# Four PSUM banks for the weights' product, norms beside the k projection, three fp32 transposes for a pair instead of five

## The diff under test

- The blocks of the weights' product alternate between banks 0, 1 and banks 6, 7, so a block waits for the copy out of the block before the last instead of the last one.
- The steps c stand earlier: steps 2 to 5 beside tiles 3 to 9, steps 6 to 9 beside blocks 0, 2, 4, 6; the LoRA weights are prepared at block 1 instead of block 7.
- Tiles 6 to 8 are normalized between the six q\*k products, tiles 6 and 7 transposed beside the k projections, and the inputs 6 to 9 are loaded ahead of the alpha weights; input 2 is loaded by GpSimd's queue. The router's product of the first tiles uses banks 0, 6 and 7 in turn.
- The a and b sums share one tile (one transpose), and the exponential of bmp is written into rows 64 to 103 of bmp itself (one transpose); VectorE takes the a and b rows out in two copies.
- From step 10 on `w_exp` stands ahead of `decays` on ScalarE; the exponentials `epr` and `cwr` move from the even step into the odd step after it.

```diff
         def rm_bank(i):
-            return bank[0] if i < HEAD else bank[4] if i < L else bank[3]
+            if i < HEAD:
+                return bank[(0, 6, 0, 6, 0, 7)[i]]
+            return bank[4] if i < L else bank[3]
+
+        def vo_bank(kb, hf):
+            return bank[6 * (kb % 2) + hf]
...
         def schedule(n):
-            chain = {6: 2, 7: 3, 8: 4}
+            chain = {3: 2, 5: 3, 7: 4, 9: 5}
             for i in range(L):
                 yield i, None, chain.get(i)
-            chain = {2: 5, 3: 6, 5: 7, 6: 8, 7: 9}
+            chain = {0: 6, 2: 7, 4: 8, 6: 9}
             for kb in range(KCH):
                 yield None, kb, chain.get(kb)
...
         def ln_tile(i):
-            t = {1: 7, 3: 8, 5: 9, 7: 10, 8: 11}.get(i) if i < L else i + 2
+            t = {1: 9, 7: 10, 8: 11}.get(i) if i < L else i + 2
             return t if t is not None and t < NS else None
 
         def xT_tile(i):
-            t = {1: 6, 3: 7, 5: 8, 7: 9, 9: 10}.get(i) if i < L else i + 1
+            t = {0: 8, 2: 9, 9: 10}.get(i) if i < L else i + 1
...
-            for i in range(3, HEAD):
+            for i in range(2, HEAD):
                 load_x(i)
             load_w("wk", dwk, wk_h, 0)
             load_w("wk", dwk, wk_h, 1)
             e.memset(ones_h[:], 1.0).then_inc(s_const, 1)
-            e.memset(av2[:], 0.0).then_inc(s_const, 1)
-            e.memset(bq2[:], 0.0).then_inc(s_const, 1)
+            e.memset(ab2[:], 0.0).then_inc(s_const, 1)
+            for i in range(HEAD, L):
+                load_x(i)
             load_w("wal", dwal, wal_h, 0)
...
-            for i in range(HEAD, NXH):
+            for i in range(L, NXH):
...
-                if 2 <= i <= L:
+                if i == HEAD:
+                    e.wait_ge(s_lg, HEAD - 2)
+                if i == L:
+                    e.wait_ge(s_voa, KCH)
+                elif 2 <= i < L:
                     e.wait_ge(s_qsb, i - 1 if i < HEAD else i)
                 if i - L >= 1:
...
-                if 2 <= i <= L:
+                if i == HEAD:
+                    e.wait_ge(s_lg, HEAD)
+                if i == L:
+                    e.wait_ge(s_vod, KCH)
+                elif 2 <= i < L:
                     e.wait_ge(s_prod, i - 1 if i < HEAD else i)
...
-                if i > 0 and (i < L or i == NS - 1):
+                if 2 <= i < HEAD:
+                    e.wait_ge(s_lg, i - 1)
+                elif HEAD <= i < L or i == NS - 1:
                     e.wait_ge(s_lg, i)
...
                 for hf in range(2):
-                    if kb > 0:
-                        e.wait_ge((s_voa, s_vod)[hf], kb)
+
+                    if kb >= 2:
+                        e.wait_ge((s_voa, s_vod)[hf], kb - 1)
+                    elif kb == 1:
+                        e.wait_ge((s_qsb, s_prod)[hf], L)
                     elif hf == 0:
                         e.wait_ge(s_lg, HEAD)
                     else:
...
-                        ins = e.matmul(bank[hf][:],
+                        ins = e.matmul(vo_bank(kb, hf)[:],
                                        wv_h[:, m * 1024 + kb * 128:m * 1024 + (kb + 1) * 128],
                                        wo_h[:, m * 1024 + hf * 512:m * 1024 + (hf + 1) * 512],
                                        start=(m == 0), stop=(m == 7))
...
                 e.wait_ge(s_bq, 2 * p + 2)
+                e.wait_ge(s_av, 2 * p + 2)
                 bo = (p % RB) * 128
-                e.transpose(bank[2][:, 128:256], bq2[:, bo:bo + 128], idf[:])
-                e.wait_ge(s_av, 2 * p + 2)
-                e.transpose(bank[2][:, 0:128], av2[:, bo:bo + 128], idf[:]).then_inc(s_abT, 1)
+                e.transpose(bank[2][:, 256:384], ab2[:, bo:bo + 128], idf[:]).then_inc(s_abT, 1)
...
             def back(p):
 
-                e.wait_ge(s_ab, p + 1)
+                e.wait_ge(s_ab, 2 * p + 2)
                 if p > 0:
                     e.wait_ge(s_g, p)
                 e.wait_ge(s_bmp, p + 1)
+                e.wait_ge(s_ee, p + 1)
                 e.transpose(bank[2][:, 0:128], bmp[:], idf[:])
-                e.wait_ge(s_ee, p + 1)
-                e.transpose(bank[2][:, 128:256], eet[:], idf[:])
                 e.wait_ge(s_pz, p + 1)
-                e.transpose(bank[2][:, 256:384], pz[:], idf[:]).then_inc(s_bk, 1)
...
             for i in range(HEAD):
                 k(i)
+                if i in (2, 4):
+                    xT(HEAD + i // 2 - 1)
...
             def decays(p):
-                po = p % RP
-                e.wait_ge(s_ab, p + 1)
+                e.wait_ge(s_ab, 2 * p + 2)
...
                 else:
                     e.wait_ge(s_const, NCONST)
-                e.activation(out=eet[0:40, :], in_=bmp[0:40, :], func=AF.Exp,
+                e.activation(out=bmp[64:104, :], in_=bmp[0:40, :], func=AF.Exp,
                              bias=pt[:, 127:128]).then_inc(s_ee, 1)
-                if p >= RP:
-                    e.wait_ge(s_ncf, p - RP + 1)
-                for r in (0, 64):
-                    e.activation(out=epr[r:r + 40, po:po + 1], in_=pt[:, 127:128],
-                                 func=AF.Exp).then_inc(s_ep, 1)
                 e.wait_ge(s_zt, p + 1)
                 if p > 0:
                     e.wait_ge(s_pz, p)
                 zo = (p % 2) * 128
                 e.activation(out=lnz[:], in_=zt[:, zo:zo + 128], func=AF.Ln).then_inc(s_lnz, 1)
+
+            def carry_weights(p):
+                po = p % RP
+                if p >= RP:
+                    e.wait_ge(s_ncf, p - RP + 1)
+                e.wait_ge(s_pt, p + 1)
+                for r in (0, 64):
+                    e.activation(out=epr[r:r + 40, po:po + 1], in_=pt[:, 127:128],
+                                 func=AF.Exp).then_inc(s_ep, 1)
                 e.wait_ge(s_pz, p + 1)
                 if p >= RP:
                     e.wait_ge(s_s, 2 * (2 * (p - RP) + 1) + 2)
...
-            ln_rstd(HEAD)
+            ln_rstd(6)
+            xnt_out(6)
+            ln_rstd(7)
+            xnt_out(7)
+            ln_rstd(8)
...
                 if c is not None:
+                    if c >= L and 0 <= c - 6 < NS:
+                        w_exp(c - 6)
                     if c % 2 == 0 and 0 <= c // 2 - 1 < NP:
                         decays(c // 2 - 1)
                     if c % 2 == 1 and 0 <= (c - 3) // 2 < NP:
+                        carry_weights((c - 3) // 2)
                         gate_exp((c - 3) // 2)
-                    if 0 <= c - 6 < NS:
+                    if c < L and 0 <= c - 6 < NS:
                         w_exp(c - 6)
                 if j >= 0:
                     silu(j)
...
-                bo = (p % RB) * 128 + 32 * s
-                e.tensor_reduce(bq2[:, bo:bo + 8].unsqueeze(2),
+                bo = (p % RB) * 128 + 64 + 32 * s
+                e.tensor_reduce(ab2[:, bo:bo + 8].unsqueeze(2),
                                 qs(i).rearrange("p (h w) -> p h w", h=H),
                                 axis=AX.X, op=ALU.add).then_inc(s_bq, 1)
...
-                              bank[2][:, 0:384].rearrange("p (a n) -> p a n", a=3)[:, :, 0:40]).then_inc(s_bkc, 1)
+                              bank[2][:, 0:192].rearrange("p (a n) -> p a n", a=3)[:, :, 0:40]).then_inc(s_bkc, 1)
...
                 if p > 0:
                     e.wait_ge(s_ebt, p)
                     e.wait_ge(s_ep, 2 * p)
-                e.tensor_copy(absb[:], bank[2][0:40, 0:256]).then_inc(s_ab, 1)
-                e.wait_ge(s_ab, p + 1)
+                e.tensor_copy(absb[:, 0:128], bank[2][0:40, 256:384]).then_inc(s_ab, 1)
+                e.tensor_copy(absb[:, 128:256], bank[2][64:104, 256:384]).then_inc(s_ab, 1)
+                e.wait_ge(s_ab, 2 * p + 1)
                 e.tensor_tensor_scan(pt[:], absb[:, 0:128], absb[:, 0:128], 0.0, op0=ALU.add,
...
             wab_parts()
             for i in range(HEAD):
                 qk(i)
+                if i % 2 == 0:
+                    ln_stats(HEAD + i // 2)
+                else:
+                    norm(HEAD + i // 2)
+            for i in range(HEAD):
                 bq(i)
-            ln_stats(HEAD)
-            norm(HEAD)
...
-                if kb == KCH - 1:
+                if kb == 1:
                     lb_parts()
...
-            for i in range(3):
+            for i in range(2):
                 e.dma_start(xbuf(i), dx[rows(i)[0], rows(i)[1], :]).then_inc(s_xhead[i], 16)
```

More of the change, by code:

```diff
@@ L93, in build_nc @@
         area = sb("area", [128, 7 * D])
-        av2 = sb("av2", [128, RB * 128])
-        bq2 = sb("bq2", [128, RB * 128])
+        ab2 = sb("ab2", [128, RB * 128])
         absb = sb("absb", [40, 256])
@@ L102, in build_nc @@
         bmp = sb("bmp", [128, 128])
-        eet = sb("eet", [128, 128])
         pz = sb("pz", [128, 128])
@@ L215, in wait_w @@
             e.wait_ge(s_w[name][half], 16)
-        NCONST = 15
+        NCONST = 13
         def schedule(n):
-            chain = {6: 2, 7: 3, 8: 4}
+            chain = {3: 2, 5: 3, 7: 4, 9: 5}
```

(21 more changed lines are left out.)

## The program it belongs to

```python
xn = layernorm(x)                               # x: 16 x 2048 x 1024
q, k, v = xn @ W_q.T, xn @ W_k.T, xn @ W_v.T    # q, k: 8 heads of 64; v: 1024
b = (q * k).sum(-1) / 8                         # per token and head
a = -softplus(xn @ W_alpha_w.T + W_alpha_b).sum(-1)
# recurrence over tokens, per head, in the log domain:
ln_t  = logaddexp(a_t + ln_{t-1}, b_t)
num_t = exp(a_t) * num_{t-1} + exp(b_t) * v_t
y_t   = sum over heads of num_t / exp(ln_t)
s = y @ W_o.T
gating = softmax(xn @ router_w.T + router_b).astype(bf16)
g = silu(xn @ base_w.T + base_b + 2 * LoRA(xn, gating))   # 8 experts, rank 8
out = x + s * g
```

## The kernel as it stood

| | before |
|---|---|
| median of 3 runs | 581.12 us (580.66 to 582.02) |
| the profiled execution | 582.1 us, span 580.6 us on its slowest core (569.7 to 580.6 us) |
| TensorE matmul busy | 522.1 us, 90% of the span |
| VectorE, ScalarE, GpSimd busy | 394.4 us, 306.8 us, 249.1 us |
| granted TensorE clock, mean of the span | 0.968 on the slowest core, 0.968 to 0.988 on all |

### Its profile

How to read it: one execution, slowest core, us unless ns; L and a number is a source line. 1 busy time by engine, 2 the same in 40 slices (tenths; PEclk the granted TensorE clock), 3 DMA queues, 4 the chain that set the end, 5 groups by cost and what they waited for, 6 DMA issues and landing times.

```text
span 580.6 us, 10635 instructions; the slowest of 8 cores (569.7 to 580.6 us)
## 1 busy us (share of the span) xinstructions
PE 522.1 (90%) x2824; PEld 236.5 (41%) x2824; DVE 394.4 (68%) x739; ACT 306.8 (53%) x545; POOL 249.1 (43%) x200
## 2 busy tenths in 40 slices
PE   2797897958799999999999999999999999699996
PEld 1343343424244444444444444444444444244442
DVE  4765567346877777777777786868686657656534
ACT  2423444123376766656565656566666665656521
POOL 8100003145444444444455555555554545477232
PEclk9997899879799999999999999999999999989998
DMA  8999905721434344445445444444332323354331
GB/s 178 224 278 171 205 2 184 145 72 41 141 99 146 126 144 131 140 130 147 146 146 146 143 117 144 145 146 147 113 130 87 130 89 115 112 166 155 113 142 73
DMA packets 25570, 78.49 MB, mean 135 GB/s; under 512 B 7076, under 2 KB 7204, under 8 KB 24744
## 3 DMA queue, kind: packets, MB, share of 16 engines
q1 hardware_dynamic: 22488, 63.66, 34.8%
q0 software_dynamic: 3024, 14.16, 12.2%
HBM read 70.33 MB, written 16.91 MB: 150 GB/s over the span
## 4 chain that ended last, share of the span: by engine, by line
PE 59%; ACT 13%; DVE 13%; issue 11%; DMA 2%; DVEq 1%; ACTq 0%; SPq 0%
PE bank L458 17%; PE bank L368 16%; PE bank L475 13%; PE bank L435 4%; DVE pt L894 3%; DMA xb<-x 2%; ACT area L697 2%; ACT L604 2%; PE bank L507 2%; PE bank L480 2%; DVE pz L920 1%; ACT pzb L691 1%; PE bank L360 1%; ACT L697 1%; ACT al_sb L631 1%
## 5 line engine op out<-in xcount | busy, mean ns | idle before, releaser
L295 POOL TENSOR_TENSOR area<-area 128x1024 f32<-128x1024 f32 x31 | 73.0, 2356 | 205.9 <-DVE area L835 205.9
L458 PE MATMUL bank<-wvo_h,xnt_h 128*128 128x512 bf16 x512 | 122.2, 389 | 13.2 <-ACT al_sb L631 8.2
L475 PE MATMUL bank<-wb_h,xnt_h 128*128 128x512 bf16 x512 | 121.5, 380 | 0.0
L458 PEld LDWEIGHTS bank<-wvo_h,xnt_h 128*128 128x128 bf16 x512 | 49.5, 99 | 74.9 <-issue 25.9
L322 POOL TENSOR_TENSOR pzb<-pzb,bkc 128x1024 f32<-128x1024 f32 x32 | 75.3, 2353 | 10.5 <-DMA pzb<-pzs 10.5
L959 DVE TENSOR_TENSOR area<-bank,bbc 128x512 f32<-128x512 f32 x64 | 43.6, 682 | 44.5 <-PE bank L480 44.0
L475 PEld LDWEIGHTS bank<-wb_h,xnt_h 128*128 128x128 bf16 x512 | 48.5, 98 | 55.0 <-issue 0.8
L325 POOL TENSOR_SCALAR_AFFINE_SELECT pzb<-pzb 128x1024 f32<-128x1024 f32 x32 | 63.7, 1990 | 6.5 <-POOL pzb L322 6.5
L368 PE MATMUL bank<-wq_h,xnt_h 128*128 128x512 bf16 x256 | 62.6, 388 | 2.8 <-DMA wq_h<-wq 1.5
L368 PE MATMUL bank<-wal_h,xnt_h 128*128 128x512 bf16 x256 | 63.5, 393 | 0.0
L368 PE MATMUL bank<-wk_h,xnt_h 128*128 128x512 bf16 x256 | 59.7, 379 | 0.0
(11 more groups left out here) (130 smaller groups left out, 735.4 us busy)
## 6 DMA issues: line engine op xcount, KB each, us to landing
pzb<-pzs SPq DMA_DIRECT2D x32, 512.0 KB, 3.9
area<-x SPq DMA_DIRECT2D x32, 512.0 KB, 3.7
out<-area SPq DMA_DIRECT2D x31, 512.0 KB, 6.0
xb<-x SPq DMA_DIRECT2D x23, 512.0 KB, 5.6
wv_h<-wv POOLq DMA_DIRECT2D x2, 1024.0 KB, 31.1
wo_h<-wo POOLq DMA_DIRECT2D x2, 1024.0 KB, 32.2
wb_h<-wb POOLq DMA_DIRECT2D x2, 1024.0 KB, 12.2
pzb<-x POOLq DMA_DIRECT2D x3, 512.0 KB, 15.2
```

The lines of the kernel that those rows point to most:

```text
L295: e.tensor_tensor(xr(j), xr(j), tb(j), op=ALU.add).then_inc(s_o, 1)
L458: ins = e.matmul(bank[4 + hf][:], xnt(j, kk), wvo_h[:, co:co + 512], start=(kk == 0), stop=(kk == KCH - 1))
L475: e.matmul(bank[6 + hf][:], xnt(j, kk), wb_h[:, co:co + 512], start=(kk == 0), stop=False)
```

## On the chip

New time over old: 0.9536, so faster.

The changed kernel took 554.6 us (554.43 to 555.24 in its undisturbed executions) against 581.6 us before (four runs; the 581.12 above is of three): ratio 0.9536, 95% interval [0.9506, 0.9566], or 27 us faster. Two of four timed executions of the changed kernel had one die at a lower clock (608 and 631 us); they are left out on both sides, as in all comparisons here.

A forecast was written before the change was run, and what follows sets the result against it. TensorE was taken to bound the steady loop, with waits for copies and chains in head and product. About 24 us there plus net 6 us in the loop gave 30 us saved: 551 us, range 541 to 562.

The forecast's parts named there:

- head, product, the two tiles behind it and their clock: Head and weights' product: waits of 9.5, 4.2 and 4 us removed plus 6 us of clock, about 24 us saved.
- the loop was forecast at 6: Steady loop: 3 us from transposes and 6 us from alpha's exponential, less 3 us for the second copy, net 6 us.
- The product's wait of 9.5 us: Weights' product: TensorE's wait for ScalarE's copy of the last block, 9.5 us, should go.
- The 4.2 us of the gates' wait for `bkc`: Just behind the product: 4.2 us of wait should go, where LoRA preparation stood ahead of that copy on VectorE.
- The head: 4 us saved: Head: of 17.3 us waiting for normalized inputs and 2.8 us for the router's sums, 4 us saved.
- The clock: 6 us back: Head and product: clock falls after gaps, 3.4 us lost per 20 us stretch, 6.8 in two; 6 us back.
- The transposes, 3 us saved: Steady loop: two transposes fewer a pair, at most 8.8 us of busy time; overlapping, so counted as 3 us saved.
- the second copy of the rows, 3 us lost: Steady loop: second copy delays VectorE ahead of the base sums that free TensorE's banks; 3 us taken off.
- Alpha's exponential: 6 of 8.2 us: Steady loop: u's 8.2 us wait for alpha's exponential should mostly go; 6 us counted as saved.
- The rival: Crowded chains block TensorE in the product; later base sums stall pairs, 32 us: about 583 us; slower given 0.03.

## Review

### Why the prediction came out right, and which of its steps did not

27 us less (0.9536, interval 0.9506 to 0.9566) was forecast as 30 less, 551 us against the 554.6 measured. The sum was nearly right; its terms were not where the time went. That the errors cancelled is luck: head, product, the two tiles behind it and their clock were forecast at 24 us and measured 14.0 up to q(12), the q matmul of tile 12; the loop was forecast at 6, and loop and end measured 13.7.

**Main cause: the order of ScalarE's instructions, above all `epr` and `cwr` taken out of the even step.** In the kernel before, these two exponentials stood in the even step of each pair, ahead of copies and exponentials that TensorE waits for; now they stand in the odd step after it, and from step 10 on `w_exp` stands ahead of the decays. `cwr` needs `pz`, which VectorE makes only at the end of the chain, and ScalarE runs its list in order: what stood behind `cwr` waited with it. With this order alone put into the kernel before, it took 560.2 us instead of 581.6, 21 of the 27 us; with this order alone taken out of the changed kernel, it took 577.5 us, 23 more. (The two need not agree, as the parts overlap.) Up to q(10), the q matmul of the first tile behind the product, only `epr` and `cwr` can be the cause, since `w_exp` keeps its place there. In the nine pairs from q(12) to q(30), with only `w_exp` put back behind the decays, nothing moved (265.6 us), so moving `epr` and `cwr` is enough for the loop's gain; whether moving `w_exp` alone would be enough too was not run. In the whole run of the kernel before, ScalarE stood 14.2 us ahead of `cwr`, waiting for `pz`; after, none of its idle time there is put down to `pz` (groups of ScalarE by form: busy, mean ns, idle ahead; first before, then after):

```profile
L681 ACT ACTIVATE cwr<-pz 40x128 bf16<-40x128 f32 x32 | 9.9, 309 | 14.6 <-DVE pz L920 14.2
```

```profile
L703 ACT ACTIVATE cwr<-pz 40x128 bf16<-40x128 f32 x32 | 9.9, 309 | 0.8
```

The Trainium skill says the same of the engine ("TensorE: Matmul & The Clock Gate", the table of its specifications): the queues of ScalarE and VectorE are strictly first in, first out. The timeline below agrees: the copy of a block that TensorE had finished by 118.25 us started at 124.09, behind `cwr`, which waited 2.43 us.

**The product's wait of 9.5 us.** The product is the eight blocks of W_v W_o, and its wait for ScalarE's copies was put down to the two banks. It was an in-order wait first. Before, the longest of its two parts (6.6 us) reads so in ScalarE's timeline:

```profile
122.46 0.64 ACT L681 ACTIVATE cwr<-pz 40x128 bf16<-40x128 f32 x2 [2.43 <-DVE pz L920]
123.13 1.06 ACT L691 ACTIVATE pzb<-pzb 128x1024 f32<-128x1024 f32 x1
124.09 0.58 ACT L637 ACTIVATE wvo_h<-bank 128x512 bf16<-128x512 f32 x1
```

The block's copy stands behind `cwr` and `w_exp`. The new order alone, on two banks, cut the wait from 9.5 to 3.0 us and the product from 45.8 to 38.4. The wait at this block fell by 3.5 us, as much as `cwr`, its wait and `epr` had taken together (0.64, 2.43 and 0.41). The banks are worth 6.6 us, measured only where the steps stand closer together: the changed kernel with two banks took 561.2 us.

Part of the 6.6 us was the slowest core's own: on six of the eight cores the same wait was 4.7 us. On the slowest core and one other, `pz` itself took 2.2 and 2.1 us there instead of 0.28, and the wait was 6.6 and 6.5 us.

**The 4.2 us of the gates' wait for `bkc`**, VectorE's copy of the transposed rows. Forecast as gone with the LoRA preparation moved off its path; there it went, but another came in the product. Steps 10 and 11, the two tiles behind the product, lost it and its lower clock (36.5 to 28.9 us). In the trace before, the preparation takes 2.8 us on VectorE right ahead of that copy, and a small difference ahead of it took 1.64 us instead of 0.17; which of the earlier steps and the moved preparation removed the wait was not tried apart. Block 4 of the product now waits 3.9 us for `bkc` on the slowest core. The trace shows why: two small VectorE operations ahead of the copy, `gn_h` and `gx_h`, took 2.33 and 2.36 us there instead of 0.18 and 0.49 (rows in the last section). On three of the eight cores neither was lengthened, and that wait is 0; on the other five it is 1.1 to 3.9 us.

**The head: 4 us saved** by new places for the norms and loads ahead of the product. Mis-sized, and in sum of the wrong sign: the product started 3.7 us later than before (99.1 against 95.3). The transposes of tiles 8 and 9 waited 2.2 and 3.5 us for VectorE, and one more chain step stands ahead of the product. With the old norms and loads put back beside the rest, the product started another 2.2 us later (557.6 us in all): the new norms help a little where they are. By difference, what else changed in the head costs about 6 us, an estimate from 3.7 and 2.2; how much of it is the earlier steps was not measured.

**The clock: 6 us back.** What each stage's granted clock leaves off full speed, length times (1 - clock), summed to 18.2 us before and 7.2 after, so at most 11 us came back on the slowest cores, in the product, steps 10 and 11, the head and the end. Averaged over the eight cores it was 13.8 and 6.3, so 7.6. Both are upper bounds, as part of the lower clock falls on time in which TensorE waits anyway, so they do not show by how much the 6 was off.

**The transposes, 3 us saved, against the second copy of the rows, 3 us lost.** Right in sum: five transposes and one copy put back together measured 554.9 us, no difference. In the nine pairs the two transposes fewer take 2.0 us of busy time off TensorE, and q waits 2.4 us more for the base sums. The transposes start 0.11 us apart though each shows 274 ns.

**Alpha's exponential: 6 of 8.2 us**, the wait of u, the first matmul of a tile's back part, in the loop. Right in kind: all 8.2 us lay in the nine pairs, 0.4 us is left in the whole kernel, and the nine pairs gained 9.5 us. Credit went partly to `w_exp`, whose place makes no difference in the loop once `epr` and `cwr` are moved.

**The end**, behind q(30) (4.2 us), was not in the sum. The wait of u for the state's sum fell from 4.7 to 2.8 us, and the stage's granted clock rose from 0.96 to 0.98; the new order alone on the kernel before gave 3.9 of the 4.2.

The rival, later base sums that stall each pair by 2 us, was there in kind: about 0.4 us in each of the nine pairs, against three of them before.

### What to carry to other kernels

An instruction on an engine that runs its list in order costs what it waits, not what it takes: `cwr`, 0.64 us a pair, held up copies and exponentials that TensorE needed. Look in the groups for an instruction with little busy time and much idle time ahead of it put down to another engine, and if its result is needed late, move it behind the work that is needed soon. Where a wait names a copy and a full buffer, look first at what stands ahead of that copy, and only then for more buffers; and where several parts are changed at once, run the cheap one alone before crediting the large one.

### What the runs showed of the hardware

Small VectorE operations grew to five to thirteen times their length beside a GpSimd operation. Timelines of the changed kernel, VectorE (the first row undisturbed), then GpSimd:

```profile
102.44 0.18 DVE L972 TENSOR_TENSOR gn_h<-gs,ig 128x16 bf16<-128x16 f32 x1
...
116.44 2.33 DVE L972 TENSOR_TENSOR gn_h<-gs,ig 128x16 bf16<-128x16 f32 x1
118.94 2.36 DVE L980 TENSOR_TENSOR gx_h<-gn_h,lg 128x128 bf16<-128x128 bf16 x2 [0.17 <-DVE gn_h L972]
```

```profile
116.39 2.35 POOL L327 TENSOR_TENSOR pzb<-pzb,bkc 128x1024 f32<-128x1024 f32 x1 [7.96 <-DMA pzb<-pzs]
118.93 1.99 POOL L330 TENSOR_SCALAR_AFFINE_SELECT pzb<-pzb 128x1024 f32<-128x1024 f32 x1 [0.20 <-POOL pzb L327]
```

A 128 x 16 product, 0.18 us elsewhere, ended at 118.77 us, right after the GpSimd addition that had started just before it (118.74). In the kernel before, on its slowest core, `pz` took 2.17 us at 120.21 us in the same way instead of 0.28, which is 1.9 of the 2.43 us that `cwr` waited there; in the loop `pz` takes 0.28 us and `cwr` waits 0.6 us for it all the same. The Trainium skill states it ("SBUF — State Buffer", section "SBUF: two separate sides"): the port pair that VectorE and GpSimd share is locked for a whole instruction, for a VectorE operation with two SBUF inputs against a GpSimd one that reads SBUF, and the other blocks. The trace agrees for these operations, which have two SBUF inputs; no run here moved the GpSimd work away.
